# Query and key projections made once per layer for 16 heads, split once, and carried to their rows by DMA

## The chip, the cores and the metric

The kernel runs on one core of a Trainium2 chip. The metric is the device time of one launch in microseconds (us), taken as the median of the runs shown. A profile of one execution on the same core gives the trace from which the rows below are read. A core has TensorE (PE: matrix products into PSUM, an accumulation memory of eight banks), VectorE (DVE), ScalarE (ACT), GpSimd (POOL) and SyncE (SP), which issues DMA transfers; each runs its own instruction stream in order and waits on semaphores that the others raise.

## The reference, cut to what matters

The input is four sequences of 512 tokens by 128 features. Each passes four blocks, `LAYERS = ("latent", "ffn", "causal", "ffn")`, each added to its input after a layer norm:

```
latent: q, k, v projections with bias -> per head 8 -> 32 latent, rotary, causal softmax, back, output projection
causal: q, k, v -> 16 heads of 8, causal softmax, output projection
ffn:    q, k, v -> 16 heads of 8, full softmax, Wo + bo, layer norm,
        router softmax over 8 experts, top 2, gelu(x We1) We2 gated and summed, layer norm
```

For the causal and ffn blocks, which the change concerns, each head's scores are `q @ k.T / sqrt(8)`, followed by a softmax over the keys and a product with v.

## The kernel before

**Order of the work.** A hardware loop runs twice; each pass takes two sequences, numbered s = 0 and 1. All compute of a pass is listed as tasks by `sequence_tasks` (name, engine, cost in ns, what must come before). The class `Plan` lays these out once, when the kernel is built: a greedy list schedule over engine clocks with the costs of the task list, a latency for each engine (`LATENCY`), the eight PSUM banks and three slots of the tile `wide`, with priorities from the length of the rest of the chain, a lead for sequence 0 (`LEAD`) and an offset for each kind of task (`SOON`). The result is one fixed order for each engine (`PLAN.order`). On the chip every engine walks its order and waits on semaphores, so the costs decide only the order, not the time. Sequence 1 starts when the latent attention of sequence 0 is done.

**An attention layer.** `norm`, `apply`, `yT` give the transposed normed input `turned`; `v` gives the values. The 16 heads go in four groups g of four heads j. For a group, `max` tasks (line 824) compute score tiles of 128 queries by up to 512 keys into PSUM, and VectorE takes each row's negative maximum (line 1101). `fold` splits the maxima into two parts, `mT` transposes them, and they are written into rows of the query operand, so that the second pass of scores, `st` (line 842, keys by queries), already has the maximum subtracted: ScalarE takes its exponential into `wide` (line 947), and `av` (line 854) multiplies with the values, four heads side by side in 32 columns each. `oT` transposes and divides; `cT` and `wo` end the layer. In ffn layers the router and eight experts (`h`, lines 886 to 888; `o`, line 895) follow. The `max` and `st` tiles of one sequence and the experts of the other alternate on TensorE.

**Split operands.** Scores are made by one pass of a reduced-precision product, so q and k are held in two parts, high (rounded) and low (the rest). A head's 32 rows of the contraction hold q high, q low, q high against k high, k high, k low: 24 rows, and two more for the maxima (`M_ROW = 24`). For this the weights are laid out in advance, each head's 8 columns three times (`wrep`, one 128-column set for each group).

**What the change touches.** For every group of an ffn or causal layer, `pq` and `pk` (line 781) project q and k with `wrep` over 512 tokens in full precision, two instructions each. ScalarE takes the masked rounded part into `part` (line 938), VectorE subtracts it (line 1091) into the query operand (`q_x` for s = 0, `q_lat` for s = 1) or into `k_all`. ScalarE then copies each head's 32 rows of `k_all` into that head's own key operand in `k_ops` (task `spread`, line 978), whose other rows are zero, so that a product over all 128 rows sees one head alone. Query and key operands have two buffers, g % 2; writing group g waits for the last `st` tile of group g - 2. `k_ops[:, 1]` serves the latent layer first and is cleared by GpSimd (line 739) before sequence 1's ffn layer. In the latent layer the operands come by another path (`m1`, `m2`), with the maxima at row 96. SyncE issues the loads of the preparation, two loads of x in each pass and two stores at its end (line 725).

Before the loop a preparation builds the weights; VectorE's part is a chain in which each step waits for the one before, and TensorE's small projections wait for it at the count `PREP_REP`.

Of the kernel before, what the change touches and what calls it, by code (L numbers as in the profile page):

```python
# [28 lines left out]
P = 128  # L29
# [6 lines left out]
NG = H // GH  # L36
E = 8
# [3 lines left out]
M_ROW = 24  # L41
M_ROW_LAT = 96
# [3 lines left out]
LEAD, GRAIN, SWITCH = 47976, 100, 0  # L46
SOON = {"apply": -88373, "av": 10395, "be2": -17408, "bias": 63213, "cT": 77115, "end": 9923,
# [4 lines left out]


def constants():
# [30 lines left out]
    s = i % 32  # L85
    put("q_low", ((s >= 8) & (s < 16)).astype(np.float32)[:, None])
    put("k_low", ((s >= 16) & (s < 24)).astype(np.float32)[:, None])
    put("k_one", ((s == M_ROW) | (s == M_ROW + 1)).astype(np.float32)[:, None])
    put("lq_low", ((i >= 32) & (i < 64)).astype(np.float32)[:, None])
    put("lk_low", ((i >= 64) & (i < 96)).astype(np.float32)[:, None])  # L90
    put("lk_one", np.stack([(i - M_ROW_LAT) // 2 == j for j in range(GH)], 1).astype(np.float32))
# [14 lines left out]
LATENCY = {"pe": 198, "dve": 200, "act": 200, "pool": 80}  # L106
SPREAD = 520
# [3 lines left out]
def sequence_tasks(s):  # L111
# [6 lines left out]
    for L, kind in enumerate(LAYERS):  # L118
# [14 lines left out]
        for g in range(NG):  # L133
            used = ("pe", ("st", s, L, g - 2, 0, GH - 1)) if g >= 2 else None
            if kind != "latent":
                for n, free in (("pq", used), ("pk", ("act", ("spread", s, L, g - 1, GH - 1)) if g else None)):
                    name = (n, s, L, g)
                    add("pe", name, 4 * PASS, ("act", ("yT", *here)), ("pe", ("pk", s, L, g - 1)) if g else None)
                    add("act", name, 575, ("pe", name))
                    add("dve", name, 663, ("act", name), free)  # L140
                for j in range(GH):
                    add("act", ("spread", s, L, g, j), SPREAD, ("dve", ("pk", s, L, g)), used,
                        ("act", ("spread", s, L, g, j - 1)) if j else None)
# [13 lines left out]
            for j in range(GH):  # L157
                for qt in range(QT):
                    n = QT if kind == "ffn" else qt + 1
                    name = ("max", s, L, g, j, qt)  # L160
                    made = [("m2q", s, L, g, j), ("m2k", s, L, g, j)] if kind == "latent" else \
# [224 lines left out]
def hybrid_kernel(nc, x, wa, ba, q2l, q2lb, kv2l, kv2lb, l2o, l2ob, wqk, wqkb, cproj, cprojb,  # L386
                  wqkv, wo_b, wq, wk, wv, wo, bo, wr, we1, be1, we2, be2, g1, b1, g2, b2, const, out):
    with ExitStack() as ctx:
# [318 lines left out]
        def z_part(s, L, n):  # L707

            return queries(s, L, 0, 0) if n else k_all[:, s]
# [571 lines left out]
```

## Time and profile before

| what | value |
|---|---|
| median of three runs | 1768.9 us (1768.82 to 1773.37) |
| profiled execution, span from first to last instruction | 1770.0 us |
| mean granted TensorE clock | 0.964 of full speed |
| TensorE marked busy | 1654.1 us, 93% |
| VectorE, ScalarE busy | 1098.7 us, 62%; 1071.9 us, 61% |
| GpSimd busy | 43.5 us, 2% |
| preparation, before the first load of x | 44.6 us |

The profiled execution is one run with the profiler on; its own time is its span, 1770.0 us, and lies 1.1 us above the median. Shares are of the span. A matrix product is marked busy from its start to a modelled end, and products are pipelined, so marks of neighbours overlap. An idle stretch is put down to the engine whose signal ended it; "issue" is idle time that no signal in the profile explains.

### The profile page before, as it was taken

To read this page: it belongs to the slowest core of one execution; us is meant where nothing else is said; L and a number is where in the kernel's file an instruction comes from. 1 tells how busy PE (TensorE), PEld (TensorE's weight loads), DVE (VectorE), ACT (ScalarE), POOL (GpSimd) and SP (SyncE) were. 2 spreads that over 40 slices of the span, in tenths; PEclk is the share of its full clock that TensorE was granted. 3 is DMA by queue.
4 is the path that set the end of the run, shared out by engine and by line. 5 is a ranking of instruction groups with operands and counts; after the bars stand their busy time and mean duration, and the time that the engine had idled before them with its cause. 6 is when DMAs were issued, how large, how long until landed. Compare 5 with 4: busy or idle time off the path is not lost. (4 is left out here: it accounts for less than half of the span.)

```text
span 1770.0 us, 28625 instructions
## 1 busy us (share of the span) xinstructions
PE 1654.1 (93%) x9666; PEld 1017.9 (58%) x9666; DVE 1098.7 (62%) x2686; ACT 1071.9 (61%) x1918; POOL 43.5 (2%) x45
## 2 busy tenths in 40 slices
PE   3798999999999999999949989999999999999997
PEld 2344445456885554568834434545678665545686
DVE  6673876883447787853237569677634578687242
ACT  1364557776557767876315545687764577777742
POOL 0000000000000000000000000010000000000000
PEclk8898989999999999999979899899999999999999
DMA  5000000000000000000000000000000000000000
GB/s 138 12 1 1 1 1 1 1 1 1 1 1 1 1 1 1 1 1 1 7 20 1 1 1 1 1 1 1 1 1 1 1 1 1 1 1 1 1 7 7
DMA packets 15036, 10.10 MB, mean 6 GB/s; under 512 B 6304, under 2 KB 12720, under 8 KB 14896
## 3 DMA queue, kind: packets, MB, share of 16 engines
q1 hardware_dynamic: 14672, 8.22, 1.7%
q8 instruction: 90, 1.47, 0.3%
q14 instruction: 50, 0.41, 0.1%
q0 software_dynamic: 224, 0.00, 0.0%
HBM read 7.17 MB, written 1.05 MB: 5 GB/s over the span
## 5 line engine op out<-in xcount | busy, mean ns | idle before, releaser
L1101 DVE TENSOR_REDUCE nmax<-ps 128x1 f32<-128x512 f32 (+3 forms) x1024 | 559.0, 585 | 117.3 <-PE ps L824 109.9
L947 ACT ACTIVATE wide<-ps 128x512 f32<-128x512 f32 (+3 forms) x1024 | 487.7, 522 | 206.1 <-PE ps L842 197.6
L824 PE MATMUL ps<-k_ops,q_lat 128*128 128x512 f32 (+7 forms) x640 | 266.4, 420 | 3.5 <-ACT wide L947 2.2
L842 PE MATMUL ps<-q_lat,k_ops 128*128 128x512 f32 (+3 forms) x640 | 253.5, 410 | 1.3 <-ACT wide L947 1.3
L998 ACT ACTIVATE wide<-ps,be_sb 128x512 f32<-128x512 f32 x256 | 167.5, 693 | 141.6 <-PE ps L888 138.4
L895 PE MATMUL ps<-we_sb,wide 128*128 128x128 f32 x2048 | 241.3, 276 | 3.7 <-ACT wide L998 1.6
L895 PEld LDWEIGHTS ps<-we_sb,wide 128*128 128x128 f32 x2048 | 235.3, 192 | 16.1 <-ACT wide L998 13.9
L854 PE MATMUL ps<-wide,va 128*16 128x512 f32 (+3 forms) x2048 | 230.7, 525 | 6.3 <-ACT wide L947 5.4
L1215 DVE SCALAR_TENSOR_TENSOR ctxs<-ps,gates,ctxs 128x128 f32<-128x128 f32 x256 | 72.0, 344 | 216.8 <-PE ps L895 216.8
L938 ACT ACTIVATE part<-ps,cst 128x512 fp32r<-128x512 f32 x160 | 109.7, 687 | 110.4 <-PE ps L781 108.3
L824 PE MATMUL ps<-k_ops,q_x 128*128 128x512 f32 (+3 forms) x384 | 164.8, 430 | 2.1 <-ACT wide L947 1.1
L842 PE MATMUL ps<-q_x,k_ops 128*128 128x512 f32 (+3 forms) x384 | 159.1, 420 | 2.5 <-ACT wide L947 1.1
L842 PEld LDWEIGHTS ps<-q_lat,k_ops 128*128 128x128 f32 x640 | 126.3, 199 | 56.5 <-issue 43.5
L824 PEld LDWEIGHTS ps<-k_ops,q_lat 128*128 128x128 f32 (+1 forms) x640 | 127.9, 200 | 53.5 <-issue 44.9
L978 ACT CAST k_ops<-k_all 32x512 fp32r<-32x512 f32 x192 | 117.8, 614 | 13.1 <-PE ps L842 6.6
L840 PE MATMUL ps<-mask_bf,ident_bf 128*128 128x128 bf16 x512 | 118.6, 232 | 4.6 <-ACT q_lat L953 2.8
L822 PEld LDWEIGHTS ps<-mask_bf,ident_bf 128*128 128x128 bf16 x512 | 50.1, 98 | 124.8 <-issue 64.5
L822 PE MATMUL ps<-mask_bf,ident_bf 128*128 128x128 bf16 x512 | 118.8, 232 | 2.3 <-DVE k_ops L1091 0.7
L886 PE MATMUL ps<-k_all,we_parts 128*128 128x512 f32 x256 | 109.7, 429 | 0.0
L840 PEld LDWEIGHTS ps<-mask_bf,ident_bf 128*128 128x128 bf16 x512 | 50.2, 98 | 97.6 <-issue 66.6
L781 PE MATMUL ps<-turned,wrep 128*128 128x512 f32 x192 | 100.2, 607 | 2.7 <-ACT turned L957 2.0
L888 PE MATMUL ps<-k_all,we_parts 128*128 128x512 f32 x256 | 100.4, 392 | 0.0
(182 smaller groups left out, 1833.6 us busy)
## 6 DMA issues: line engine op xcount, KB each, us to landing
wide<-L_ffn_We_dram SPq DMA_DIRECT2D x1, 2048.0 KB, 10.5
xs<-L_attn_a_x_dram SPq DMA_DIRECT2D x4, 256.0 KB, 3.4
out_dram<-xs SPq DMA_DIRECT2D x4, 256.0 KB, 2.3
cst<-const_dram SPq DMA_DIRECT2D x1, 691.0 KB, 4.2
wide<-L_attn_a_c_attn_w_dram SPq DMA_DIRECT2D x1, 192.0 KB, 4.2
wide<-L_attn_b_w_qkv_dram SPq DMA_DIRECT2D x1, 192.0 KB, 4.3
rows<-L_ffn_ln_g_dram SPq DMA_DIRECT2D x2, 64.0 KB
rows<-L_ffn_ln_b_dram SPq DMA_DIRECT2D x2, 64.0 KB
```

Of the source, the lines that this page charges most:

```text
L822: pe.matmul(bank[:, n - P:n], ident_bf[:], mask_bf[:, 0, :], start=True, stop=False, skip_group_check=True)
L824: pe.matmul(bank[:, 0:n], q[:, qt * P:(qt + 1) * P], k[:, 0:n], start=(kind == "ffn"), stop=True, skip_group_check=True)\
L840: pe.matmul(bank[:, lo:lo + P], ident_bf[:], mask_bf[:, 1, :], start=True, stop=False, skip_group_check=True)
L842: pe.matmul(bank[:, lo:T], k[:, kt * P:(kt + 1) * P], q[:, lo:T], start=(kind == "ffn"), stop=True, skip_group_check=True)\
L854: ins = pe.matmul(bank[32 * j:32 * j + 2 * HD, lo:T], va[:, s, kt, GH * g + j, :], wide[:, slot, j, lo:T], start=(kt == QT - 1), stop=(kt ...
L886: pe.matmul(bank, w_high, z_part(s, L, 0), start=True, stop=False)
L895: ins = pe.matmul(bank[:, t * P:(t + 1) * P], wide[:, PLAN.slot[name], ch, t * P:(t + 1) * P], we2_sb[:, e, ch, :], start=(ch == 0), stop= ...
L938: ins = act.activation(part[:, n % 2], bank, ACT.Copy, scale=c(rows_low))
L947: act.activation(wide[:, slot, j, lo:T], bank_of(*name)[:, lo:T], ACT.Exp, scale=scale).then_inc(st_done, 1)
L978: act.copy(keys(s, L, g, j)[lo:hi], k_all[lo:hi, s, :].bitcast(F32)).then_inc(spread, 1)
L998: act.activation(wide[:, PLAN.slot["o", s, L, e], ch, :], bank_of(*name), ACT.Gelu, bias=be1_sb[:, e * FC + ch:e * FC + ch + 1]).then_inc( ...
L1101: dve.tensor_reduce(nmax[:, s, j, qt:qt + 1], bank_of(*name)[:, 0:n], AX.X, ALU.max, negate=True).then_inc(sm_done, 1)
```

## The change

q and k of a full-attention or causal layer are projected once for all 16 heads (`w_qk`, 128 columns for q and for k), instead of once for each group. ScalarE copies the rounded part and VectorE subtracts it, once each, into `split_qk` (q and k, high and low). From there, for each group, SyncE brings the parts to their rows with 15 transfers (task `move`): three of 32 partitions by 512 for the query operand (high, low, high at rows 0, 32, 64) and twelve of 8 partitions by 512, three for each head's key operand. The `spread` copies of ScalarE are gone. The maxima now stand at row 96 in every layer, so `max` contracts 96 rows, `mT` copies 32 rows instead of adding 128, and the ones that meet them are written into `k_ops` once, in the preparation. A move waits for both projections of its layer, for the last `st` tile two groups earlier, and once for GpSimd's clearing; `max` waits for the 15 transfers. The tile of values is 12 columns wide for each head instead of 16, `mx_lat`, `k_all` and `wrep` are gone, and the expert layer's split input lies in `split_qk`. The plan has SyncE as a fifth engine, new offsets for its tasks and new costs for these; with them the order of the work of all engines is laid out anew.

```diff
+VW = 12
...
-M_ROW = 24
-M_ROW_LAT = 96
...
+M_ROW = 96
...
-LEAD, GRAIN, SWITCH = 47976, 100, 0
-SOON = {"apply": -88373, "av": 10395, "be2": -17408, "bias": 63213, "cT": 77115, "end": 9923,
...
+LEAD, GRAIN, SWITCH = 22795, 1, 0
+SOON = {"apply": -191304, "av": 11557, "be2": 449393, "bias": 203729, "cT": -120596, "end": 364395,
...
-LATENCY = {"pe": 198, "dve": 200, "act": 200, "pool": 80}
-SPREAD = 520
+LATENCY = {"pe": 198, "dve": 200, "act": 200, "pool": 80, "sp": 1900}
+ISSUE = 470
+Q_MOVES, K_MOVES = 3, 3 * GH
...
-                for n, free in (("pq", used), ("pk", ("act", ("spread", s, L, g - 1, GH - 1)) if g else None)):
-                    name = (n, s, L, g)
-                    add("pe", name, 4 * PASS, ("act", ("yT", *here)), ("pe", ("pk", s, L, g - 1)) if g else None)
-                    add("act", name, 575, ("pe", name))
-                    add("dve", name, 663, ("act", name), free)
-                for j in range(GH):
-                    add("act", ("spread", s, L, g, j), SPREAD, ("dve", ("pk", s, L, g)), used,
-                        ("act", ("spread", s, L, g, j - 1)) if j else None)
+                if g == 0:
+                    for n in ("pq", "pk"):
+                        add("pe", (n, *here), 4 * PASS, ("act", ("yT", *here)))
+                        add("act", (n, *here), 480, ("pe", (n, *here)))
+                        add("dve", (n, *here), 663, ("act", (n, *here)))
+                add("sp", ("move", s, L, g), ISSUE * (Q_MOVES + K_MOVES), ("dve", ("pq", *here)),
+                    ("dve", ("pk", *here)), used, ("sp", ("move", s, L, g - 1)) if g else None)
...
+                    made = [("dve", ("m2q", s, L, g, j)), ("dve", ("m2k", s, L, g, j))] if kind == "latent" else \
+                        [("sp", ("move", s, L, g))]
                     k = QT * j + qt - 1
                     order = ("pe", ("max", s, L, g, k // QT, k % QT)) if k >= 0 else None
-                    add("pe", name, span(n), *(("dve", x) for x in made), order,
-                        ("act", ("spread", s, L, g, j)) if kind != "latent" else None)
+                    add("pe", name, span(n), *made, order)
...
-        tasks["act", ("spread", 1, 1, 0, 0)][1].append(("pool", ("zero", 1, 0)))
+        tasks["sp", ("move", 1, 1, 0)][1].append(("pool", ("zero", 1, 0)))
...
-        wrep = sb("wrep", [P, 4, NG, P])
+        w_qk = sb("w_qk", [P, 4, P])
...
-        va = sb("va", [P, 2, QT, H, 2 * HD])
+        va = sb("va", [P, 2, QT, H, VW])
...
-        mx_lat = sb("mx_lat", [P, QT, P], F32R)
+        split_qk = sb("split_qk", [P, 2, 2, 2, T], F32R)
...
-        k_all = sb("k_all", [P, 2, T], F32R)
...
-                step(dve.memset(wrep[:], 0.0))
                 step(dve.memset(bq_m2[:], 0.0))
                 step(dve.memset(mx[:].bitcast(F32), 0.0))
-                step(dve.memset(mx_lat[:].bitcast(F32), 0.0))
-                step(dve.memset(k_ops[:, 0].bitcast(F32), 0.0))
+                step(dve.memset(k_ops[0:96, 0].bitcast(F32), 0.0))
...
-                    for r in range(3):
-                        step(dve.tensor_copy(
-                            wrep[:, m].rearrange("p g (j s) -> p (g j) s", j=GH)[:, :, 8 * r:8 * r + 8],
-                            src.rearrange("p (h i) -> p h i", h=H)))
+                    step(dve.tensor_copy(w_qk[:, m, :], src))
+                for j in range(GH):
+                    step(dve.tensor_copy(k_ops[96:P, :, :, j, :],
+                                         c("lk_one")[96:P, j:j + 1].unsqueeze(2).unsqueeze(3)
+                                         .broadcast_to([32, 2, 2, T])))
...
-                    for r in range(3):
-                        step(dve.tensor_copy(
-                            wrep[:, 2 + m].rearrange("p g (j s) -> p (g j) s", j=GH)[:, :, 8 * r:8 * r + 8],
-                            ps[:, 0, (2 + m) * P:(3 + m) * P].rearrange("p (h i) -> p h i", h=H)))
+                    step(dve.tensor_copy(w_qk[:, 2 + m, :], ps[:, 0, (2 + m) * P:(3 + m) * P]))
...
-            return queries(s, L, 0, 0) if n else k_all[:, s]
+            return split_qk[:, s, 0, n, :]
...
+                    for name in PLAN.order["sp"]:
+                        what, s, L, g = name
+                        sp.wait_ge(misc_done, max(read("misc", "pq", s, L), read("misc", "pk", s, L)))
+                        if g >= 2:
+                            sp.wait_ge(st_full, count("scores", "st", s, L, g - 2, 0, GH - 1))
+                        if name == ("move", 1, 1, 0):
+                            sp.wait_ge(zeroed, 1)
+                        full = moved[s][g % 2]
+                        for r, low in enumerate((0, 1, 0)):
+                            sp.dma_start(queries(s, L, g, 0)[32 * r:32 * r + 32].bitcast(F32),
+                                         split_qk[32 * g:32 * g + 32, s, 0, low, :].bitcast(F32)).then_inc(full, 16)
+                        for j in range(GH):
+                            head = 32 * g + HD * j
+                            for r, low in enumerate((0, 0, 1)):
+                                at = 32 * r + HD * j
+                                sp.dma_start(keys(s, L, g, j)[at:at + HD].bitcast(F32),
+                                             split_qk[head:head + HD, s, 1, low, :].bitcast(F32)).then_inc(full, 16)
...
-                            pool.memset(k_ops[:, 1].bitcast(F32), 0.0).then_inc(zeroed, 1)
+                            pool.memset(k_ops[0:96, 1].bitcast(F32), 0.0).then_inc(zeroed, 1)
...
-                            w = wrep[:, (0 if kind == "ffn" else 2) + int(what == "pk"), name[3], :]
+                            w = w_qk[:, (0 if kind == "ffn" else 2) + int(what == "pk"), :]
...
-                                made = max(made, ("pq", s, L, g), key=PLAN.n_read["misc"].get)
-                                pe.wait_ge(spread, count("spreads", "spread", s, L, g, j))
-                            pe.wait_ge(misc_done, read("misc", *made))
-                            q, k = queries(s, L, g, j), keys(s, L, g, j)
-                            if kind == "latent":
-                                q, k = q[0:96], k[0:96]
+                                pe.wait_ge(moved[s][g % 2], 16 * (Q_MOVES + K_MOVES) * PLAN.n_moves["move", s, L, g])
+                            q, k = queries(s, L, g, j)[0:96], keys(s, L, g, j)[0:96]
...
-                            turn((mx_lat if kind == "latent" else mx[:, s]).bitcast(F32), name)
+                            turn(mx[:, s].bitcast(F32), name)
...
-                                ins = pe.matmul(bank[32 * j:32 * j + 2 * HD, lo:T],
+                                ins = pe.matmul(bank[32 * j:32 * j + VW, lo:T],
...
-                        if what in ("pq", "pk", "m2q", "m2k"):
+                        if what in ("pq", "pk"):
+                            act.wait_ge(misc_full, count("misc", *name))
+                            act.copy(split_qk[:, s, int(what == "pk"), 0, :], bank_of(*name)).then_inc(highs, 1)
+                        elif what in ("m2q", "m2k"):
...
-                        elif what == "spread":
-                            g, j = name[3:]
-                            act.wait_ge(misc_done, read("misc", "pk", s, L, g))
-                            if g >= 2:
-                                act.wait_ge(st_full, count("scores", "st", s, L, g - 2, 0, GH - 1))
-                            if name == ("spread", 1, 1, 0, 0):
-                                act.wait_ge(zeroed, 1)
-                            lo, hi = 32 * j, 32 * j + 32
-                            act.copy(keys(s, L, g, j)[lo:hi], k_all[lo:hi, s, :].bitcast(F32)).then_inc(spread, 1)
...
+                        elif what in ("pq", "pk"):
+                            bank = filled(name)
+                            dve.wait_ge(highs, count("highs", *name))
+                            m = int(what == "pk")
+                            dve.tensor_tensor(split_qk[:, s, m, 1, :], bank, split_qk[:, s, m, 0, :].bitcast(F32),
+                                              ALU.subtract).then_inc(misc_done, 1)
+                        elif what in ("m2q", "m2k"):
...
-                                dst = queries(s, L, g, 0)
-                                dve.wait_ge(misc_done, read("misc", "pq", s, L, g))
-                                dve.tensor_tensor(dst, bank, dst.bitcast(F32), ALU.add).then_inc(misc_done, 1)
+                                dst = queries(s, L, g, 0)[96:P]
+                                dve.tensor_copy(dst, bank[96:P, :]).then_inc(misc_done, 1)
```

## Rows read from the trace of the kernel before

**Rows 1.** The page, busy us, share of the span and instructions of each engine.

```profile
PE 1654.1 (93%) x9666; PEld 1017.9 (58%) x9666; DVE 1098.7 (62%) x2686; ACT 1071.9 (61%) x1918; POOL 43.5 (2%) x45
```

**Rows 2.** Busy us (instructions) by stretch: PE, PEld, DVE, ACT, POOL; clock; DMA; GB/s.

```profile
1030.00:1166.00 136.00, 131.53 (x630) 63.79 (x631) 100.46 (x199) 79.27 (x145) 1.01 (x1) 0.91 0.00 1
...
1472.00:1554.00 82.00, 80.21 (x503) 43.05 (x501) 62.06 (x133) 59.84 (x121) 1.01 (x1) 1.00 0.00 1
```

**Rows 3.** Groups by line: xcount | busy us, mean ns | idle before, releasers.

```profile
L978 ACT CAST k_ops<-k_all 32x512 fp32r<-32x512 f32 x192 | 117.8, 614 | 13.1 <-PE ps L842 6.6 <-DVE k_all L1091 2.5
...
L938 ACT ACTIVATE part<-ps,cst 128x512 fp32r<-128x512 f32 x160 | 109.7, 687 | 110.4 <-PE ps L781 108.3 <-PE ps L766 0.3
...
L781 PE MATMUL ps<-turned,wrep 128*128 128x512 f32 x192 | 100.2, 607 | 2.7 <-ACT turned L957 2.0 <-DVE nmax L1101 0.4
...
L1091 DVE SCALAR_TENSOR_TENSOR k_all<-ps,cst,part 128x512 fp32r<-128x512 f32 x48 | 35.8, 747 | 20.1 <-ACT part L938 11.3 <-PE ps L781 6.4 <-issue 2.3
...
L1128 DVE COPY m_rows<-ps 32x512 f32<-32x512 f32 x16 | 11.1, 697 | 14.2 <-PE ps L766 14.0
...
L739 POOL MEMSET k_ops<- 128x4096 f32 x2 | 7.0, 3515 | 273.9 <-PE ps L766 273.9
...
L959 ACT CAST k_all<-ps 128x512 fp32r<-128x512 f32 x8 | 4.8, 594 | 0.0
...
L1163 DVE TENSOR_TENSOR q_x<-ps,k_all 128x512 fp32r<-128x512 f32 x4 | 2.8, 692 | 2.0 <-ACT k_all L959 2.0
```

**Rows 4.** Chain of waits by line, then the projection's group, both 1354 to 1700 us.

```profile
by line: PE ps L842 15.3%; PE ps L854 13.9%; PE ps L824 13.6%; PE ps L895 11.5%; PE ps L781 5.6%; PE ps L766 4.2%; issue 3.7%; ACT k_ops L978 3.5%; PE ps L886 3.3%; ACT wide L947 3.1%; PE ps L888 3.0%; PE ps L887 3.0%; PE ps L840 2.6%; DVE 
...
L781 PE MATMUL ps<-turned,wrep 128*128 128x512 f32 x64 | 33.5, 610 | 1.1 <-ACT turned L957 0.8 <-DVE nmax L1101 0.2
```

**Rows 5.** Timeline, both sequences in attention: start us, us, engine, line, operation.

```profile
1556.39 1.02 PE L781 MATMUL ps<-turned,wrep 128*128 128x512 f32 x2
...
1556.85 0.79 PE L824 MATMUL ps<-k_ops,q_x 128*128 128x512 f32 x1
...
1557.48 0.39 PE L842 MATMUL ps<-q_x,k_ops 128*128 128x512 f32 x1
...
1557.71 0.40 PE L824 MATMUL ps<-k_ops,q_x 128*128 128x512 f32 x1
...
1558.64 1.05 PE L854 MATMUL ps<-wide,va 128*16 128x512 f32 x8
```

**Rows 6.** Timeline: sequence 1's layer start, then its group 2, last layer.

```profile
1554.57 0.58 ACT L957 COPY turned<-ps 128x512 f32<-128x512 f32 x1
...
1559.97 0.40 PE L824 MATMUL ps<-k_ops,q_lat 128*128 128x512 f32 x1
...
1602.23 0.73 PE L842 MATMUL ps<-q_lat,k_ops 128*128 128x512 f32 x2
...
1606.64 0.47 PE L824 MATMUL ps<-k_ops,q_lat 128*128 128x512 f32 x1
```

**Rows 7.** DMA issues: count, KB each, median us from issue to landing.

```profile
out_dram<-xs SPq DMA_DIRECT2D x4, 256.0 KB, 2.3
...
rows<-L_attn_a_cproj_b_dram SPq DMA_DIRECT2D x1, 64.0 KB, 4.8
```

**Rows 8.** Timeline of the preparation: SyncE's loads, VectorE's chain, TensorE's first small projections.

```profile
4.13 0.42 SPq L477 DMA_DIRECT2D small<-L_attn_a_l2o_w_dram  x1
4.60 0.45 SPq L477 DMA_DIRECT2D wide<-L_ffn_Wq_dram  x1
...
8.17 1.76 DVE L539 MEMSET wrep<- 128x2048 f32 x1 [0.49 <-DVE w_m2q L538]
...
19.03 0.75 DVE L558 COPY wrep<-ys 128x128 f32<-128x128 f32 x3
...
19.83 0.68 PE L626 MATMUL ps<-cst,ctxs 32*128 32x64 f32 x2 [7.34 <-DVE wrep L558]
...
30.35 1.22 DVE L596 COPY w_lat<-ps 128x1024 f32<-128x1024 f32 x1 [0.68 <-PE ps L647]
```

More of the change, by code:

```diff
@@ L84, in constants @@
     put("sum3", np.tile(np.concatenate([i32, i32, i32, np.zeros_like(i32)], 1), (4, 1)))
[L85 to L88, printed above, removed]
     put("lq_low", ((i >= 32) & (i < 64)).astype(np.float32)[:, None])
     put("lk_low", ((i >= 64) & (i < 96)).astype(np.float32)[:, None])
-    put("lk_one", np.stack([(i - M_ROW_LAT) // 2 == j for j in range(GH)], 1).astype(np.float32))
+    put("lk_one", np.stack([(i - M_ROW) // 2 == j for j in range(GH)], 1).astype(np.float32))
     put("zero", np.zeros((P, 1), np.float32))
@@ L239 @@
              "scores": ("st", "h", "yT", "v", "cT", "zT", "gT"), "smax": ("max", "o")}
-    COUNTED = {"values": ("pe", ("av",)), "copies": ("act", ("av",)), "parts": ("act", ("pq", "pk", "m2q", "m2k")),
+    COUNTED = {"values": ("pe", ("av",)), "copies": ("act", ("av",)), "parts": ("act", ("m2q", "m2k")),
                "stats": ("dve", ("norm", "wo", "sum")), "applied": ("dve", ("apply",)),
-               "folds": ("dve", ("fold",)), "shifts": ("act", ("lift",)), "spreads": ("act", ("spread",)),
+               "folds": ("dve", ("fold",)), "shifts": ("act", ("lift",)), "highs": ("act", ("pq", "pk")),
                "zs": ("dve", ("z",)), "z_highs": ("act", ("split",)), "z_lows": ("dve", ("split",)),
@@ L299, in __init__ @@
                     start = max(start, min(banks)[0])
-                if eng == "act" and what in ("pq", "pk", "m2q", "m2k"):
+                if eng == "act" and what in ("m2q", "m2k"):
                     before = list(self.n["parts"])[-2:]
@@ L354, in __init__ @@
                     self.add(count, name)
+            if eng == "sp":
+                s, g = name[1], name[3]
+                self.n_moves[name] = sum(x[1] == s and x[3] % 2 == g % 2 for x in self.n_moves) + 1
             if eng == "pe" and what in ("st", "h") and name[-1] == 0:
@@ L667, in hybrid_kernel @@
         normed = sem("normed")
-        spread = sem("spread")
+        highs = sem("highs")
+        moved = [[sem(f"moved{s}{n}") for n in range(2)] for s in range(2)]
         folded = sem("folded")
@@ L684, in hybrid_kernel @@
         turn_sems = [x_in, misc_full, misc_done, st_full, st_done, sm_full, sm_done, av_done, o_copied,
[L685 removed]
+                     parts, highs, *moved[0], *moved[1], normed, folded, shifted, z_ready, z_high, z_low, logits, exped,
                      gdiff, gated, var_ready,
@@ L936, in _ @@
                             else:
-                                rows_low = {"pq": "q_low", "pk": "k_low", "m2k": "lk_low"}[what]
-                                ins = act.activation(part[:, n % 2], bank, ACT.Copy, scale=c(rows_low))
+                                ins = act.activation(part[:, n % 2], bank, ACT.Copy, scale=c("lk_low"))
                             ins.then_inc(parts, 1)
@@ L1079, in _ @@
                             g, j = name[3], name[-1] % GH
[L1080 to L1090 removed]
+                            dst = keys(s, L, g, j) if what == "m2k" else queries(s, L, g, j)
+                            if g >= 2:
+                                dve.wait_ge(st_full, count("scores", "st", s, L, g - 2, 0, GH - 1))
                             dve.scalar_tensor_tensor(out=dst, in0=bank, scalar=add, in1=high,
@@ L1107, in _ @@
                             dve.wait_ge(sm_done, read("smax", "max", s, L, g, GH - 1, QT - 1))
-                            if kind == "latent":
-                                cols = mx_lat[:, :, M_ROW_LAT:M_ROW_LAT + 2 * GH]\
-                                    .rearrange("p t (j s) -> p j t s", s=2)
-                                high, low = cols[:, :, :, 0], cols[:, :, :, 1]
-                            else:
-                                cols = mx[:, s].rearrange("p t (j s) -> p j t s", s=32)
-                                high, low = cols[:, :, :, M_ROW], cols[:, :, :, M_ROW + 1]
+                            cols = mx[:, s, :, M_ROW:M_ROW + 2 * GH].rearrange("p t (j s) -> p j t s", s=2)
+                            high, low = cols[:, :, :, 0], cols[:, :, :, 1]
                             if g > 0:
```

27 lines of the change are left out of this document (7 added, 20 removed), and 9 rows, old and new, of the table SOON.

## The prediction

> **What bounds the kernel now.** I read the page's busy shares first. TensorE is marked busy for 93% of the span, VectorE for 62% and ScalarE for 61% [rows 1], which makes TensorE the first suspect. The table by stage then shows that this holds where both sequences are in attention: in the stretch of 82 us TensorE is marked busy for 80.2, VectorE for 62.1 and ScalarE for 59.8, and the granted clock is 1.00 [rows 2]. So TensorE is dense, and behind it lie two engines that are three quarters full. The groups by line give the price of what the change touches [rows 3], and the chain of waits, asked for one stretch without a latent layer (1354 to 1700 us), says how much of that lies on the path: 5.6% of the stretch is the projection line and 3.5% is ScalarE's spread copies [rows 4]. The timeline of TensorE shows what its busy marks hide: score tiles that follow each other start 0.23 us apart though each is marked 0.39 us long, and a projection pair with the score tile behind it takes from 1556.39 to 1557.48, 1.09 us, hence 0.86 us for the projection [rows 5].
>
> **Projections.** There are four sequences, three layers that are not latent, and four groups: 48 sets of q and k, 96 projections now. One for all 16 heads leaves 24, so 72 go. By slots that is 72 x 0.86 = 62 us of TensorE; by the marked time it is three quarters of 100.2 us (192 instructions, two for each), 75.2 us [rows 3, 5].
>
> **ScalarE and VectorE.** 72 of 96 low-part activations go (the row's other 64 are the latent layer's), 72 x 0.687 = 49.5 us of ScalarE. All 192 spread copies go, 117.8 us. 72 of 96 subtractions go (48 of the k row and 48 more of the same length for q), 72 x 0.747 = 53.8 us of VectorE. The 24 that stay become a plain copy and a plain subtraction; the nearest rows are the copy of 594 ns and the subtraction of 692 ns of the expert layer's split, so they do not grow [rows 3]. The row-maximum step changes from an add over 128 rows, the same form as that subtraction, to a copy of 32 rows, whose row is 697 ns, 48 times: no change. A tile that contracts 96 rows instead of 128 moves as many columns, and value weights of 12 columns instead of 16 leave the 512 moving columns as they are; I put both at nothing, which needs no cover, as no instruction is added.
>
> **What of it is on the path.** In the stretch of 346 us the chain holds 5.6% = 19.4 us of projections and 3.5% = 12.1 us of spreads [rows 4]. Three quarters of the first and all of the second are 26.6 us. The stretch holds 64 of the 192 instructions, so the whole program gives 3 x 26.6 = 80 us. This agrees with the 75.2 us of marked TensorE time. The low end is the 62 us of slots; the high end is 75.2 us plus all spreads on the chain, 3 x 12.1 = 36, so 111 us. I take 77, between the two readings that agree.
>
> **Startup.** Of VectorE's serial preparation the change removes the 1.76 us clearing of the old weights and its gap, and six copies that take twice 0.75 us become two (0.5); a clearing of 512 columns goes as well, an estimated quarter of 1.76 us, 0.5. It adds four copies of 32 partitions by 2048 elements ahead of the signal that the first small projections wait for (they start at 19.83, right behind the last of the six copies [rows 8]). The trace has no such copy. From below it is bounded by the clearing of 2048 elements, 1.76 us, and from above by twice the copy of 1024 elements out of PSUM, 2 x 1.22 = 2.45 us [rows 8]; I take 2.2, nearer the copy, so 8.8 us. Net 8.8 - 1.8 - 1.0 - 0.5, about 5 us later (2.8 to 6.5), and the rest of the preparation follows in series.
>
> **The moves.** Per sequence, layer and group SyncE now issues 15 transfers, 720 in all: three of 64 KB and twelve of 16 KB. Loads are issued at 4.13 and 4.60 us, 0.47 us apart [rows 8], so a move is 14 x 0.47 + 0.45 = 7.0 us of issuing. The trace has no transfer within the on-chip memory. The nearest rows are the store of 256 KB that lands 2.3 us after issue and a load that lands after 4.8 us among the startup loads [rows 7]; I take 2.3, since a store also starts on the chip. A move is then 9.3 us from its release to its last byte, at worst 11.8. Queued behind a move on SyncE are the other sequence's move and, at the end of the pass, the stores; for the move waits the score tiles of its group, and behind those the whole of TensorE's fixed order. One move, sequence 1's first after the latent layer, also takes over from ScalarE the wait for GpSimd's clearing of its keys, 3.5 us each time [rows 3]; the layer change that starts together with it (output projection, norm, transposition) hides it, and without that it would hold SyncE for at most 2 x 3.5 us.
>
> Two places lose latency. From group 2 on, a buffer comes free with the last score tile of two groups earlier. In the rows that tile ends at 1602.96 and the first tile of group 2 starts at 1606.64, 3.7 us later [rows 6]; 9.3 is 5.6 more, 24 times. At a layer's start the copy of the transposed input ends at 1555.15 and the first tile starts at 1559.97, 4.8 us later [rows 6]; now two projections (1.7), a copy (0.6), a subtraction (0.7) and a move make 12.3, which is 7.5 more, 12 times. Bare, that is 134 + 90 = 224 us. Cover for the first kind is the score stage of the group before, which uses the other buffer: 16 tiles at 0.23 and four value products at about 1 us [rows 5] are 7.7 us, more than 5.6. Cover for the second is the other sequence, which in each pass is inside attention or experts when a layer starts. Without either cover the bare sum is the cost. I leave 10 us of it.
>
> The order of all engines is also laid anew, with other offsets. No row prices an order that has not run. From below, a better one can at most close TensorE's unmarked time, 1770 - 1654 = 116 us, of which some 45 are preparation; from above, a worse one costs stalls like those of the first and fourth rival below. I take zero.
>
> The Trainium skill speaks against such moves: "DMA: Bandwidth & Descriptors", Rules for kernel authors, says that many small transfers should be joined and that below 64 KB one pays mostly overhead. The same page, Anatomy of one DMA, fits 2 us of fixed cost to a transfer (issued from GpSimd); 15 of them in series would be an estimated 30 us a move. The startup rows [rows 7, 8] agree that a transfer lasts several times its issue, but loads issued every 0.47 us overlap in flight, so the sum pays the landing once.
>
> **Sum.** The profiled execution has a span of 1770.0 us; the median of the runs is 1768.9, 1.1 lower. 1770 - 77 + 5 + 10 = 1708, less 1.1: **1707 us**.
>
> **Rivals.**
> *First: the moves land later than the order was laid for (slower).* The new order counts a move at 15 x 470 ns and 1.9 us behind it, 8.95 us; by my rows it is 9.3 to 11.8, so 0.35 to 2.9 us late. TensorE's order is fixed, and a tile that waits holds all that follows. If all 48 moves are on the path this costs 17 to 139 us; at 4.8 us of landing the time is 1707 - 10 + 139 = 1836. It decides from (77 - 5) / 48 = 1.5 us late per move on. For it: the 3.7 us turnaround shows that first tiles are placed close behind their operands. Against it: the store's 2.3 us, only 0.35 us more than the order counts, and the 7.7 us of score work on the other buffer that can stand between.
>
> *Second: TensorE is not the bound.* Its marks include pipeline time [rows 5]; then only the spreads on the chain come out, 36 us: 1770 - 36 + 5 + 10 - 1 = 1748. For it: the 0.23 us slots under 0.39 us marks. Against it: TensorE idles for only 1.8 us of 82 [rows 2], and the projections are themselves on the chain [rows 4]. The Trainium skill, "Perfetto Trace Analysis", Identifying the Most-Contended Engine, says the same of matmul busy time and would judge by the share of weight loads, here 58%; on that measure this rival would be likelier than I make it.
>
> *Third: ScalarE's relief counts in full.* The high end: 1770 - 111 + 5 - 1 = 1663. For it: the spreads stand on the chain although ScalarE is not full. Against it: part of them would be replaced on the chain by the exponentials behind them.
>
> *Fourth: nothing comes out.* Stalls of 77 - 5 = 72 us, about a third of the bare 224, take it all back, and the time stays near 1769. For it: one TensorE order serves both sequences, so each wait is paid by both. Against it: the 7.7 us of cover for the 24 waits.
>
> **How the numbers follow.** Forecast (1675 to 1735) 0.52; relief in full (below 1675) 0.15; TensorE not the bound (1735 to 1763) 0.13; nothing 0.05; late moves 0.15. About 0.3% (5 us) is what this kernel's runs can tell from no change. Faster 0.52 + 0.15 + 0.13 = 0.80, same 0.05, slower 0.15. The range goes from 1655, below the high end's 1663, to 1763, the upper end of the third case; that leaves out the slower and unchanged cases, 0.20 together.
>
> **What would show it.** The projection line with 48 instructions instead of 192 (two for each projection) and about 25 us; no spread copies; ScalarE's busy time near 1072 - 167 = 905 and VectorE's near 1099 - 54 + 5 = 1050; the first load of x about 5 us later; 720 transfers whose issue is 0.47 us and whose landing is near 2.3 us. TensorE waiting for those transfers by 10 us in all would confirm the cover, by 70 us or more the slower rival. It would go wrong if SyncE needed much more than 0.47 us for a transfer, if the fixed order put tiles right behind the moves, or if thinner work on TensorE lowered the granted clock of the attention stages from 1.00 towards the 0.91 that the stage with a latent layer shows [rows 2].

## The result, and the profile after

The changed kernel takes 1782.2 us (median of 7 runs, 1778.8 to 1806.8) where the kernel before, run beside it, takes 1769.2 (7 runs). The ratio is 1.005, 95% interval 1.0034 to 1.0066: slower by half a per cent, some 9 us. The forecast was 1707. The longest of the seven, 1806.8, is a slow run (granted clock 0.945, the others 0.950 to 0.963) and is not in the ratio.

The page of the changed kernel, busy time by engine (answers to [rows 1]; its span is 1784.2 us):

```profile
PE 1622.0 (91%) x9522; PEld 1010.1 (57%) x9522; DVE 1061.0 (59%) x2608; ACT 899.7 (50%) x1642; POOL 43.5 (2%) x45
```

All the removed work is gone: ScalarE has 172 us less, VectorE 38 less. But TensorE is marked busy only 32 us less, though the 75.2 us of marks that I counted did go, and the span less those marks grew from 116 to 162 us. The groups by line of the changed kernel (columns as in [rows 3]) say where:

```profile
L836 PE MATMUL ps<-k_ops,q_lat 96*128 96x512 f32 (+3 forms) x640 | 262.8, 415 | 16.3 <-DMA k_ops<-split_qk 12.5 <-ACT wide L962 3.5
...
L834 PE MATMUL ps<-mask_bf,ident_bf 128*128 128x128 bf16 x512 | 119.8, 235 | 9.5 <-DMA k_ops<-split_qk 8.2 <-DVE q_lat L1093 0.8 <-DVE nmax L1103 0.4
...
L797 PE MATMUL ps<-turned,w_qk 128*128 128x512 f32 x48 | 25.1, 642 | 0.6 <-ACT turned L972 0.5
```

The projection line is as forecast, 48 instructions and 25.1 us. The score tiles (L836, and the causal mask in front of them, L834) now wait for the moves, 24.9 us in 13 waits, for 48 moves. The timeline of SyncE's queue shows one move of the changed kernel and the start of the next (start us, us, engine, line):

```profile
539.51 1.80 SPq L730 DMA_DIRECT2D q_x<-split_qk  x3
541.35 8.37 SPq L736 DMA_DIRECT2D k_ops<-split_qk  x12
549.76 1.80 SPq L730 DMA_DIRECT2D q_lat<-split_qk  x3
```

TensorE's timeline on both sides of the first of them:

```profile
547.71 0.30 PE L854 MATMUL ps<-q_x,k_ops 128*128 128x128 f32 x1
551.13 0.23 PE L834 MATMUL ps<-mask_bf,ident_bf 128*128 128x128 bf16 x1 [3.11 <-DMA k_ops<-split_qk]
551.16 0.35 PE L836 MATMUL ps<-k_ops,q_x 96*128 96x128 f32 x1
551.32 0.33 PE L852 MATMUL ps<-mask_bf,ident_bf 128*128 128x128 bf16 x1
551.41 0.46 PE L854 MATMUL ps<-q_x,k_ops 128*128 128x128 f32 x1
```

The 15 issues run from 539.51 to 549.72, 10.2 us, and the first tile starts 1.4 us behind the last of them: 11.6 us for the move, where the order counts 8.95. TensorE stands for 3.1 us, and behind the wait the same 128-column tile takes 0.46 us instead of 0.30. The table by stretch, whose column behind the five engines is the granted clock, says why:

```profile
553.00:568.00 15.00, 15.00 (x71) 8.47 (x70) 5.48 (x12) 5.12 (x11) 0.00 (x0) 0.50 0.18 35
```

TensorE is busy for all of these 15 us, at 0.50 of its clock, the lower of its two levels (1.2 GHz). So here a wait of 3 us is followed by some 15 us of dense work at half speed; the second pass has the same pair, a wait of 3.1 us at 1426.7 and the lower level until 1442. A wait for a move is not the only thing that such a stretch can follow: the kernel before, which has no moves, shows 0.51 from 257 to 274 us in latent attention, with TensorE busy for all 17 us.

### The profile page after: what moved, and what is told of

Its sections match the earlier page's. It is cut to its first block and busy times, and to the rows that moved or that the text cites. A ratio compares the mean times of both kernels' runs of the same rounds, so it can differ in the third digit from the quotient of the medians.

```text
span 1784.2 us, 28355 instructions
## 1 busy us (share of the span) xinstructions
PE 1622.0 (91%) x9522; PEld 1010.1 (57%) x9522; DVE 1061.0 (59%) x2608; ACT 899.7 (50%) x1642; POOL 43.5 (2%) x45
## 5 line engine op out<-in xcount | busy, mean ns | idle before, releaser
L836 PE MATMUL ps<-k_ops,q_lat 96*128 96x512 f32 (+3 forms) x640 | 262.8, 415 | 16.3 <-DMA k_ops<-split_qk 12.5
L854 PE MATMUL ps<-q_lat,k_ops 128*128 128x512 f32 (+3 forms) x640 | 246.8, 409 | 0.6 <-DVE q_lat L1128 0.4
L866 PE MATMUL ps<-wide,va 128*12 128x512 f32 (+3 forms) x2048 | 234.2, 534 | 11.4 <-ACT wide L962 10.8
L854 PE MATMUL ps<-q_x,k_ops 128*128 128x512 f32 (+3 forms) x384 | 165.9, 440 | 4.3 <-ACT wide L962 1.9
L836 PE MATMUL ps<-k_ops,q_x 96*128 96x512 f32 (+3 forms) x384 | 165.0, 443 | 4.2 <-DMA k_ops<-split_qk 4.2
L836 PEld LDWEIGHTS ps<-k_ops,q_lat 96*128 96x128 f32 x640 | 128.1, 201 | 63.5 <-issue 35.6
L834 PE MATMUL ps<-mask_bf,ident_bf 128*128 128x128 bf16 x512 | 119.8, 235 | 9.5 <-DMA k_ops<-split_qk 8.2
L834 PEld LDWEIGHTS ps<-mask_bf,ident_bf 128*128 128x128 bf16 x512 | 50.8, 99 | 125.9 <-issue 69.6
L854 PEld LDWEIGHTS ps<-q_x,k_ops 128*128 128x128 f32 x384 | 78.6, 205 | 50.7 <-issue 38.0
L898 PE MATMUL ps<-split_qk,we_parts 128*128 128x512 f32 x256 | 106.4, 416 | 0.0
L900 PE MATMUL ps<-split_qk,we_parts 128*128 128x512 f32 x256 | 100.4, 392 | 0.0
L899 PE MATMUL ps<-split_qk,we_parts 128*128 128x512 f32 x256 | 100.1, 391 | 0.0
L836 PEld LDWEIGHTS ps<-k_ops,q_x 96*128 96x128 f32 x384 | 78.5, 206 | 32.6 <-issue 23.9
```

The lines of the kernel that those rows point to most:

```text
L834: pe.matmul(bank[:, n - P:n], ident_bf[:], mask_bf[:, 0, :], start=True, stop=False, skip_group_check=True)
L836: pe.matmul(bank[:, 0:n], q[:, qt * P:(qt + 1) * P], k[:, 0:n], start=(kind == "ffn"), stop=True, skip_group_check=True)\
L854: pe.matmul(bank[:, lo:T], k[:, kt * P:(kt + 1) * P], q[:, lo:T], start=(kind == "ffn"), stop=True, skip_group_check=True)\
L866: ins = pe.matmul(bank[32 * j:32 * j + VW, lo:T], va[:, s, kt, GH * g + j, :], wide[:, slot, j, lo:T], start=(kt == QT - 1), stop=(kt == 0 ...
L898: pe.matmul(bank, w_high, z_part(s, L, 0), start=True, stop=False)
L899: pe.matmul(bank, w_high, z_part(s, L, 1), start=False, stop=False)
```

## The experiments

Three theories stood after the result. *Late moves*: what the change saves is paid back in waits for SyncE's transfers and in the clock behind them. *Not the bound*: the removed TensorE work was not on the path, and the gain was never there. *Order*: the newly laid order is the loss. The numbers below are medians in us; the ratio is to the kernel before, run beside it, with its 95% interval; "worth" is the ratio times 1769 us, less 1769.

| run | median | ratio | worth |
|---|---|---|---|
| changed kernel | 1782.2 | 1.005 (1.0034 to 1.0066) | +9 |
| e1, before, projections cut | 1753.5 | 0.990 (0.986 to 0.993) | -18 |
| e10, before, readers cut | 1759.1 | 0.993 (0.990 to 0.996) | -13 |
| e6, before, both cut | 1713.9 | 0.970 (0.966 to 0.974) | -54 |
| e2, changed, 7 transfers a move | 1723.9 | 0.973 (0.969 to 0.976) | -48 |
| e9, changed, 4 transfers a move | 1717.5 | 0.974 (0.966 to 0.981) | -47 |
| e4, changed, 21 transfers a move | 1934.1 | 1.091 (1.086 to 1.096) | +160 |
| e8, changed, projections put back | 1821.3 | 1.026 (1.022 to 1.030) | +46 |
| v5, changed, wait by head | 1723.4 | 0.974 (0.970 to 0.978) | -45 |
| e11, v5 with projections put back | 1778.6 | 1.004 (1.002 to 1.006) | +7 |
| e3, changed, order counts the longer move | 1835.1 | 1.039 (1.033 to 1.045) | +69 |
| v6a, v5 with the order laid again | 1702.4 | 0.960 (0.956 to 0.964) | -71 |
| v6b, the same, other offsets | 1708.7 | 0.963 (0.960 to 0.967) | -65 |

**What the removed work was worth: e1, e10, e6.** In the kernel before, groups 1 to 3 project 8 of 512 columns (e1):

```diff
-                            columns_out(w, turned[:, s], name)
+                            if name[3] == 0:
+                                columns_out(w, turned[:, s], name)
+                            else:
+                                pe.matmul(open_bank(*name)[:, 0:8], w, turned[:, s, 0:8], ...)
```

> The kernel before, in its own order, with the 72 projections of groups 1 to 3 cut to 8 of their 512 columns; the reading engines repeat these 8 columns over the 512, so q and k of those groups are those of 8 tokens repeated, and everything behind a projection keeps its size. No transfer and no new order is in it: it measures what the removed TensorE work alone was worth. My forecast's term (the removed work lay on the path): 62 us less, about 1707, not above 1725. Rival, TensorE was not the bound: most of it stays, 1750 to 1769. Late moves as the cause of the changed kernel's time make this kernel fast, 1700 to 1725, since it has none.

Measured 18 us, in the rival's range: TensorE's projections alone were hardly on the path. The 8 columns still take 22.5 us of TensorE's marks, so it is not all of the 75 that went. It also misses the range that this text gives for late moves, 1700 to 1725, which took the 62 us for granted. e6 cuts the readers as well:

```diff
-                                ins = act.activation(part[:, n % 2], bank, ACT.Copy, scale=c(rows_low))
+                                w = 8 if what != "m2k" and name[3] else T
+                                ins = act.activation(part[:, n % 2, 0:w], bank[:, 0:w], ACT.Copy, scale=c(rows_low))
...
-                            act.copy(keys(s, L, g, j)[lo:hi], k_all[lo:hi, s, :].bitcast(F32)).then_inc(spread, 1)
+                            act.copy(keys(s, L, g, j)[lo:hi, 0:8], k_all[lo:hi, s, 0:8].bitcast(F32)).then_inc(spread, 1)
...
-                            dve.scalar_tensor_tensor(out=dst, in0=bank, scalar=add, in1=high,
+                            w = 8 if what in ("pq", "pk") and g else T
+                            dve.scalar_tensor_tensor(out=dst[:, 0:w], in0=bank[:, 0:w], scalar=add, in1=high[:, 0:w],
```

> The kernel before, in its own order, with everything that the change removes cut to 8 of 512 columns in groups 1 to 3 (projection left whole here; low-part activation and subtraction cut) and in all groups for the spread copies; the rest of q and k keeps old values, and four clearings are added to the preparation (about 5 us). With the run that cut the projections alone (16 us less), it prices the two halves apart. If ScalarE's and VectorE's relief counts as in my third rival: 36 us less and more, 1725 to 1740. If the fixed order of the kernel before hides it: 1760 to 1775.

The text calls the projections whole; the kernel that ran cut them too, as its row shows (144 products of 8 columns):

```profile
L803 PE MATMUL ps<-turned,wrep 128*128 128x8 f32 x144 | 22.1, 226 | 0.4 <-DVE nmax L1111 0.4
```

So e6 shrinks, in one kernel, all that the change removes; its 1714 lies below both outcomes of its text. It prices the removed work from below, because the short instructions stay: 22.1 us of TensorE's marks, and ScalarE is busy for 966.3 us where the changed kernel has 899.7. e10, the same edits with the projections whole, prices the readers alone:

> The kernel before, in its own order, with all its projections whole, but their low-part activation and subtraction cut to 8 of 512 columns in groups 1 to 3 and every spread copy cut to 8 columns; the rest of q and k keeps old values, and four clearings are added to the preparation (about 8 us, as the run that cut everything showed). That run gave 1714 and the projections cut alone 1753, of 1772. If the two reliefs add up: 1731. If ScalarE and VectorE are the bound and the projections lie beside them: near 1714 to 1722. If each hides the other, so that only both together come out: 1750 to 1765.

The waits of TensorE in e6 for the preparation (engine, line, releaser: us, times, longest):

```profile
PE ps L630 <- DVE wrep L562: 15.0, 1, 15.0
```

The four added clearings lengthen that wait from 7.3 us [rows 8] to 15.0, and the first load of x comes 5.9 us later (50.53, before 44.64). Without these 6 to 8 us e6 is worth about 60 and e10 about 20. The projections give 18, the readers 20, both together 60: over a third comes out only when both are gone, so each work lay beside the other. With the readers already short, the same shortening of the projections brings 41 (e6 less e10). That is the third outcome of e10's text: each hides the other.

**The moves: e2, e9, e4.** The changed kernel in its own order, with fewer transfers in a move (the first edit is e2; e9 also brings only the first head of k) and with more (the second, for each transfer of q, is e4):

```diff
-                            for r, low in enumerate((0, 0, 1)):
+                            for r, low in enumerate((0,)):
```

```diff
+                            for n in range(2):
+                                sp.dma_start(spare[32 * r:32 * r + 32, s, g % 2, n, :],
+                                             split_qk[32 * g:32 * g + 32, s, 0, low, 0:16].bitcast(F32))\
+                                    .then_inc(full, 16)
```

> The changed kernel, in its own order, with each move cut from 15 transfers to 7: only the first of the three row groups of k is brought, so the rows of k that stand against the low part of q and the low part of k keep old values. A move then issues for about 4.6 us instead of 10.0 and, with 1.4 behind it, ends after about 6.0, inside the 8.95 us that the order counts. Late moves: the 28 us of direct waits go, and the half-speed stretches beside them, 1740 to 1755. If the removed work was not on the path, or the newly laid order is itself the loss: 1772 to 1785.

> The changed kernel, in its own order, with four transfers in each move instead of 15: the three of q and one of k's first head; the k of the other heads and its other row groups keep old values. A move is then about 2.5 us of issuing and 1.4 behind it. The run with 7 transfers gave 1724. If only what is later than the order's count of 8.95 us costs time, nothing more comes out: 1715 to 1730. If every microsecond between a group's release and its tiles is paid: 2.0 us x 48 = 96 us more at most, 1630 to 1700.

> The changed kernel, in its own order, with six more transfers in each move (of 32 partitions, into a spare tile that nothing reads), so that a move issues for about 13.7 us instead of 10.0. Late moves: some 24 of 48 moves are waited for already, and each 3.7 us more falls on them and on some of the others, 24 x 3.7 = 89 us to 48 x 3.7 = 178 us more, 1870 to 1960. If the moves are mostly hidden and something else is the loss: under 30 us more, below 1812.

Late moves hold, and more strongly than I expected of e2, which lies 16 us below its range. With a move inside the count, the 9 us loss becomes a 48 us gain; a still shorter move gives nothing further that e9's interval (13 us either way) could show, so only what is later than the order's count is paid. Making it 3.7 us later in 48 places costs 151 us (1.091 less 1.005, of 1769). TensorE's waits of e4:

```profile
PE ps L841 <- DMA k_ops<-split_qk: 86.3, 21, 6.7
...
PE ps L839 <- DMA k_ops<-split_qk: 44.5, 8, 7.6
```

These are 131 us in 29 waits, where the changed kernel has 25 in 13 (not the 24 that e4's text supposed). The rest of the 151 is not more moves on the path but slower work: the same 9,522 instructions are marked 51 us longer (1673.0 against 1622.0), at a mean granted clock of 0.910 against 0.950.

**Put the work back: e8, e11.** The 72 removed projections run again, on TensorE alone, in front of the wait:

```diff
+                                if g and j == 0 and qt == 0:
+                                    bank = open_bank(*name)
+                                    for m in range(2):
+                                        pe.matmul(bank, w_qk[:, 2 * (kind != "ffn") + m, :], turned[:, s], ...)
                                 pe.wait_ge(moved[s][g % 2], 16 * (Q_MOVES + K_MOVES) * ...)
```

> The changed kernel, in its own order, with the 72 removed projections put back on TensorE alone: two in front of the wait for the moves of groups 1 to 3, into the bank that the first score tile then overwrites. If TensorE's removed work lay on the path and the moves are on time: 62 us more, about 1844. Late moves: the projections fill the waits of up to 3.1 us, and keep the granted clock up, so only 62 less some 20 to 45 us comes on top, 1800 to 1825. If TensorE is not the bound: under 15 us more, below 1797.

> The version that waits by head (1723), with the 72 removed projections put back on TensorE alone, two in front of the first score tile of groups 1 to 3. With the moves late, they added 39 us. If the removed TensorE work lies on the path once ScalarE and VectorE are relieved and no move is waited for: 50 to 62 us more, 1773 to 1785. If TensorE is not the bound there either: under 25 us more, below 1748.

In the changed kernel 62 us of work by slots cost 37 more. In the profile the waits for moves fall by 7 us (24.9 to 18.1), and TensorE's marks grow by 51, where the same products add 69 in e11; the mean granted clock is 0.958, against 0.950 in the changed kernel. In v5 (below), where tiles wait for moves for 0.9 us in all, they cost 52. So "not the bound" is true of the kernel before, in its order, and false once ScalarE and VectorE are relieved.

**All 15 transfers, waited for by head: v5.** The moves stay whole; each head has its own semaphore, and q counts with head 0:

```diff
-        moved = [[sem(f"moved{s}{n}") for n in range(2)] for s in range(2)]
+        moved = [[[sem(f"moved{s}{n}{j}") for j in range(GH)] for n in range(2)] for s in range(2)]
...
-                                pe.wait_ge(moved[s][g % 2], 16 * (Q_MOVES + K_MOVES) * PLAN.n_moves["move", s, L, g])
+                                pe.wait_ge(moved[s][g % 2][j], 16 * (3 if j else 6) * PLAN.n_moves["move", s, L, g])
```

> The changed kernel, in its own order, with all 15 transfers and nothing left out, but a semaphore for each head: the first score tile of a group waits for six transfers (q and its own head's k), 4.0 us of issuing and 1.4 behind it, and the later heads for three more each, 2.0 us apart, while their tiles take 0.9 to 1.6 us a head. Late moves: like the run with 7 transfers, 1722 to 1740. If what matters is when SyncE is done with the whole move, or the load of the transfers themselves: 1775 to 1785.

It is as fast as e2, with the full computation. Its row of the page:

```profile
PE 1584.1 (92%) x9522; PEld 993.3 (58%) x9522; DVE 1058.0 (61%) x2608; ACT 897.8 (52%) x1642; POOL 43.4 (3%) x45
```

And the only wait of its TensorE for a move:

```profile
PE ps L834 <- DMA k_ops<-split_qk: 0.9, 2, 0.5
```

Against the changed kernel it has the same instructions of TensorE, and the profiled spans (1784.2 and 1720.9) differ by 63 us: 25 of them are TensorE's unmarked time (162.2 to 136.8), which is what the direct waits add up to (24.9), and 38 are the same 9,522 instructions marked shorter (1622.0 to 1584.1), with a mean granted clock of 0.975 instead of 0.950. Not all of the 38 stands behind waits for moves. From 937 to 954 us the changed kernel has 0.50 in latent attention, far from any move, and v5 has 1.00 there; e2, which does not wait for moves either, has such a stretch at the same place, so this one comes and goes. At half speed these 17 us are some 8 of the 38 (an estimate). About as much, then, came behind the waits (at most 30) as in them (25). This compares one execution of each; the median clock of the changed kernel's runs is 0.955.

**The order: e3, v6a, v6b.** e3 changes two numbers, and the planner lays everything again:

```diff
-LATENCY = {"pe": 198, "dve": 200, "act": 200, "pool": 80, "sp": 1900}
-ISSUE = 470
+LATENCY = {"pe": 198, "dve": 200, "act": 200, "pool": 80, "sp": 1400}
+ISSUE = 667
```

> The changed kernel with the order laid anew by its own planner with the transfer's issue at 667 ns instead of 470 and 1.4 us behind the last one instead of 1.9, all else and the offsets kept. A move counts 11.4 us instead of 8.95, so tiles of other work should stand in front of the first score tiles. If the count was the fault: 1735 to 1760. If the length of a move and not its count is the loss, or the offsets suit only the order that they were found with: 1775 to 1800.

Worse than either outcome: with the measured count and the old offsets the planner gave an order that loses 60 us more (1.039 less 1.005), in which TensorE still waits 31 us for moves and runs at 0.933 of its clock. That the offsets suit only the count with which they were used is a guess; which placement does it is not known. v6a and v6b lay the order of v5 again, with moves counted by head, measured durations for every frequent task, and new offsets:

```diff
-            return PASS * n // QT + (106 if kind != "ffn" else 0)
+            return ((183, 243, 301, 357)[n - 1]) if kind != "ffn" else 233
...
-LEAD, GRAIN, SWITCH = 22795, 1, 0
+LEAD, GRAIN, SWITCH = 22512, 50, 0
```

> The version that waits by head (1723), nothing left out, with the order of all engines laid again by the kernel's own planner: it counts a move head by head (six, then three transfers at 660 ns, 1.4 us behind them), takes the durations of scores, exponentials, row maxima and experts as the profile shows them, and has other offsets. If the order was what is left of the loss (15 us of new waits at layer ends) and the measured durations place tiles better: 1650 to 1710. If the planner's picture is too far from the chip, as in the run whose order was laid again with the longer move alone (1835): 1735 to 1830.

> The same as the other order laid again, with a second set of offsets. If the planner's durations are right, this order comes out within 1% of that one, both 1650 to 1710. If orders differ by chance: the two lie more than 2% apart, and one of them may be above 1735.

They come out within 0.4% of each other, both in the ranges given, and 1.1 to 1.5% (19 to 25 us) below v5; the best version is 4% faster than the kernel before. Of the 17.5 us that v6a's profiled span is shorter than v5's, 6.5 are unmarked time of TensorE (130.3 against 136.8) and 11.0 shorter marks. Which of the three edits brings how much was not taken apart.

## Why the prediction was wrong

**The step that failed is the moves: "I leave 10 us of it".** They cost 55 us (1.005 less 0.974, of 1769). Its parts: an issue is 0.60 us for a transfer of q and 0.67 to 0.70 for one of k, not the 0.47 of a load [rows 8], so a move issues for 10.2 us, not 7.0; the landing is 1.4, not 2.3 [rows 7]. Together 11.4 to 11.6, just inside my worst case of 11.8 but 2.5 us beyond the order's 8.95, and so beyond the 1.5 us from which I let the first rival decide. That rival is what happened, at 55 us of the 2.5 x 48 = 120 that all moves on the path would cost. My sign for it, 70 us or more of waits for the transfers, did not come (24.9): I had priced a late move by its wait alone, and about as much came as slower work at the lower clock level. I had given that rival 0.15, because I set the landing beside the order's count and left the issue, priced from loads out of memory, unbounded from above. And the cover was no cover: I compared 7.7 us of score work with 5.6 of delay, but a fixed order puts no work in a place only because the work exists. It had put that work where a move of 8.95 us needed it.

**The term of 77 us came out as about 60, and not for my reason.** That is e6 without its clearings, a lower bound, since the short instructions stay. I took 77 because two readings agreed, 75.2 us of TensorE's marks and 80 of the chain; but the 80 are 44 of projections and 36 of spreads, so they agree by luck. TensorE's projections by themselves are 18. The chain of waits [rows 4] did show projections and spreads both on it, but a share of a chain says what the end was made of, not what comes out if the piece is gone: e1, e10 and e6 show another chain close beside. The second rival (TensorE not the bound) was right of the old order, though not with its 36 us from the spreads alone. The Trainium skill, "Perfetto Trace Analysis", Identifying the Most-Contended Engine, warns that the busy share of matmuls says little of how near TensorE is to its limit; e1 agrees with it: TensorE was marked busy for 93% of the kernel before and gave 18 us. e11 shows the other half: with the readers relieved, 52 of 62 us of TensorE work by slots count, although the share of weight loads is no higher (57%, before 58%).

**The order at zero was wrong by about 15.** TensorE's largest wait, for the normed input at layer ends and at the pass border, before and then after:

```profile
PE ps L766 <- DVE ys L1030: 38.4, 4, 21.1
```

```profile
PE ps L782 <- DVE ys L1033: 53.1, 6, 24.2
```

Here are two new waits of 5.7 us, one in each pass, and a longer one between the passes, 14.7 us in all; v5 keeps them (53.9). The new ones stand where the last layer of sequence 1 starts, which I had called covered by the other sequence. All of TensorE's unmarked time grows by 21 from the kernel before to v5 (115.9 to 136.8), so 15 is the part that these waits show.

**Startup** is 0.5 us later (first load of x at 45.16, before 44.64), not 5: the four copies take 1.22 us each, below both my bounds. This point scatters by more than that: v5, with the same preparation as the changed kernel, has it at 46.78. **Sum:** -60 removed, +1 startup, +15 order, +55 moves is +11, where 9 was measured; without the last, -44, where v5 measured -45. That the 60 hold in the new order too is argued from this sum, not shown by itself.

**As forecast:** ScalarE at 899.7 (905), VectorE at 1061 (1050), 720 transfers, no cost seen in the 96-row contraction or the 12-column values. The lower clock was named as a risk and came (0.950 over the span, before 0.964), in good part behind waits for moves. The Trainium skill, "DMA: Bandwidth & Descriptors", Rules for kernel authors, asks to join small transfers, and these moves did hurt; but v5 shows that their number is not what costs: 15 transfers are as cheap as 7 when the first tile waits for six.

## What to carry to other kernels

When work moves to a queue, price its issue from below and above, and compare the sum with what the fixed order counts: the margin between the two, times the places, is the risk. A consumer that uses a group of transfers piece by piece should wait piece by piece; here that alone turned a loss of 0.5% into a gain of 2.6%. Before crediting an engine's removed time, ask which engine lies close behind it: of about 60 us, the two halves alone gave 18 and 20.

## What was not expected of the hardware

Transfers between rows of the on-chip memory follow each other on SyncE's queue at 0.60 to 0.70 us, against 0.47 for the loads of [rows 8], and the first tile follows the last issue by 1.4 us. A wait of 3.1 us was followed by 15 us at the lower clock level although TensorE was busy throughout, in both passes; across the whole kernel that cost about as much (up to 30 us) as the waits themselves (25).
